# Rotary embedding on VectorE: one addition with a half-swapped operand in place of two half additions

**Trace summary.** The page is one execution under the profiler, slowest core; times in us unless marked ns, Lnnn a source line. Parts: engine busy times, 40 slices in busy tenths (PEclk is TensorE's granted clock), DMA queues, the critical chain, the costliest instruction groups (busy, mean ns, idle before and its releaser), DMA issues. The chain is left out here.

```text
span 1237.6 us, 28760 instructions
## 1 busy us (share of the span) xinstructions
PE 1091.7 (88%) x8044; PEld 777.2 (63%) x8044; DVE 996.4 (81%) x3180; ACT 682.5 (55%) x1713; POOL 327.6 (26%) x1025
## 2 busy tenths in 40 slices
PE   5999999999769999920498899999999999899998
PEld 4777878888644444400486555555555555699997
DVE  4899999999637769989634489999999998777774
ACT  1344443443334359989233277877877777544442
POOL 0124434344100000000000243444444443433330
PEclk9999999999779999965699899999999999899999
DMA  5111111110000004666100010000000000000000
GB/s 203 39 41 51 38 38 38 44 45 13 1 1 1 0 34 174 209 196 203 64 0 0 1 43 0 0 0 1 2 2 0 0 0 1 1 27 30 25 25 31
DMA packets 23721, 50.19 MB, mean 41 GB/s; under 512 B 3536, under 2 KB 8688, under 8 KB 23664
## 3 DMA queue, kind: packets, MB, share of 16 engines
q1 hardware_dynamic: 23664, 49.51, 12.2%
HBM read 32.72 MB, written 16.78 MB: 40 GB/s over the span
## 5 line engine op out<-in xcount | busy, mean ns | idle before, releaser
L1868 PE MATMUL down_out<-ffn_down,x_all 128*128 128x256 f32 x312 | 71.1, 391 | 70.6 <-ACT x_all L1852 70.6
L1868 PEld LDWEIGHTS down_out<-ffn_down,x_all 128*128 128x128 f32 x312 | 60.2, 196 | 81.7 <-ACT x_all L1852 71.9
L337 PE MATMUL patch_hy<-patch_w_patch,patch_patches 128*128 128x256 f32 x384 | 98.0, 408 | 8.7 <-DMA identity<-in_identity 8.0
L1151 PE MATMUL layer_pj<-ffn_gate,layer_xT 128*128 128x384 f32 x256 | 100.3, 514 | 1.4 <-ACT layer_xT L1227 1.4
L466 ACT ACTIVATE patch_probs<-patch_probs 128x512 f32<-128x512 f32 x64 | 40.3, 630 | 97.9 <-DVE patch_probs L592 97.9
L337 PEld LDWEIGHTS patch_hy<-patch_w_patch,patch_patches 128*128 128x128 f32 x384 | 75.1, 202 | 24.2 <-DMA identity<-in_identity 8.0
L1532 PE MATMUL wide_prod<-x_all,ffn_gate 128*128 (+1 forms) x192 | 83.9, 594 | 0.0
L1532 PE MATMUL wide_prod<-x_all,ffn_up 128*128 (+1 forms) x192 | 82.6, 592 | 0.0
L1233 ACT ACTIVATE layer_probs<-layer_sc 128x512 f32<-128x512 f32 x128 | 69.5, 595 | 1.9 <-PE layer_sc L1173 0.4
L441 ACT COPY patch_v_diag<-patch_v_rows 64x32 f32<-64x32 f32 x128 | 27.8, 218 | 69.0 <-PE patch_ao L376 62.2
L376 PEld LDWEIGHTS patch_ao<-patch_v_diag,patch_probsT 128*128 128x128 f32 x512 | 63.7, 196 | 2.6 <-ACT patch_probsT L461 0.6
(11 more groups left out here) (257 smaller groups left out, 2981.5 us busy)
## 6 DMA issues: line engine op xcount, KB each, us to landing
patch_patches<-in_patches SPq DMA_DIRECT2D x32, 384.0 KB, 3.0
up_rows_dram<-wide_magic_x SPq DMA_DIRECT2D x48, 256.0 KB, 2.0
x_all<-up_rows_dram SPq DMA_DIRECT2D x24, 512.0 KB, 4.4
out<-experts_result SPq DMA_DIRECT2D x32, 128.0 KB, 1.7
patch_w_patch<-in_w_patch SPq DMA_DIRECT2D x1, 768.0 KB, 5.2
patch_ffn_raw<-in_ffn_gate SPq DMA_DIRECT2D x1, 768.0 KB, 6.6
patch_ffn_raw<-in_ffn_up SPq DMA_DIRECT2D x1, 768.0 KB, 8.0
patch_ffn_raw<-in_ffn_down SPq DMA_DIRECT2D x1, 768.0 KB, 9.4
```

Of the source, the lines that this page charges most:

```text
L337: mm = pe.matmul(hy[:, 0:D], patches[:, s, c], w_patch[:, c], start=c == 0, stop=c == PC - 1)
L1151: mm = pe.matmul(pj[:, 0:QKV], xT[:, s, c], w_qkv[late][:, c], start=c == 0, stop=c == KC - 1)
L1868: mm = pe.matmul(out[:, s, 0:D], whole[:, s, c], w_down[:, c], start=c == 0, stop=c == FC - 1)
```

**Starting point.**

| what | value |
|---|---|
| median of 3 runs | 1238.44 us (1238.41 to 1239.97) |
| the profiled execution: its own time, its span | 1239.6 us, 1237.6 us |
| TensorE, VectorE, ScalarE, GpSimd busy | 88%, 81%, 55%, 26% of the span |
| 160 to 210 us (patch stage), of 50 us | TensorE 48.16, VectorE 46.52, ScalarE 21.36, GpSimd 19.62; clock 1.00 |
| 740 to 820 us (layer stage), of 80 us | TensorE 77.85, VectorE 76.28, ScalarE 63.78, GpSimd 34.39; clock 1.00 |
| 820 to 900 us (layer stage), of 80 us | TensorE 78.29, VectorE 75.55, ScalarE 63.98, GpSimd 34.81; clock 1.00 |

**Reference program.**

```python
def _rope(x, cos, sin):
    x0 = x[..., ::2]
    x1 = x[..., 1::2]
    r0 = x0 * cos - x1 * sin
    r1 = x0 * sin + x1 * cos
    return jnp.stack([r0, r1], axis=-1).reshape(x.shape)
```

**Modification.** In both stages the loop over the two halves `e`, with one addition of 128x160 each, becomes one addition of 128x320. Its second operand is the sine product with the axis of the halves read in reverse (a step of minus 8 elements between runs of 8). The addition raises the semaphore by 2, so that no count elsewhere changes.

```diff
@@ patch stage, rope
-                for e in range(2):
-                    nc.vector.tensor_tensor(qk[:, s, :, e], by_cos[:, :, e], by_sin[:, :, 1 - e], ALU.add).then_inc(rope_steps, 1)
+                nc.vector.tensor_tensor(qk[:, s], by_cos[:], by_sin[:, :, ::-1], ALU.add).then_inc(rope_steps, 2)
@@ layer stage, rope
-                for e in range(2):
-                    nc.vector.tensor_tensor(qk[:, s, :, e], by[:, 0, :, e], by[:, 1, :, 1 - e], ALU.add).then_inc(rope_steps, 1)
+                nc.vector.tensor_tensor(qk[:, s], by[:, 0], by[:, 1, :, ::-1], ALU.add).then_inc(rope_steps, 2)
```

**Forecast.** VectorE was taken to set the pace in the patch and layer stages; 4 us from the layer stage and 4 us from the patch stage, about 8 us in all, gave 1230.5 us, with a range of 1226 to 1236 us.

**Effect.** The edit hardly moved the run time (-0.41%).

With the change the kernel takes 1233.07 us (median of 20 runs, 1228.74 to 1236.04) against 1237.78 us before (20 runs, 1233.16 to 1241.26). The ratio is 0.9959, with a 95% interval of 0.9948 to 0.9970: about 5 us faster. The profiled execution of the changed kernel took 1235.65 us, with a span of 1233.6 us.

A forecast was written before the change was run, and what follows sets the result against it.

The forecast's parts named there:

- The layer term: Layer stage: one addition saves about 0.07 us on VectorE in each of 64 tiles, 4.5 us, counted as 4 us.
- The patch term: Patch stage: saving doubles beside GpSimd to about 0.15 us for some 24 tiles, 3.6 us, plus 0.5 us; about 4 us.
- The quiet tiles ahead of them: First eight patch tiles, without GpSimd beside VectorE: a saving of 0.5 us together.
- The strongest way to the other side: Both stages: negative-step read at half rate, addition 0.74 us for 0.48, adding 25 us, about 1263 us; slower overall had 0.07.
- The milder miss: TensorE or ScalarE, close behind VectorE, takes over and half the saving is lost, at 1234 us; no own chance given.

**Why the prediction was right in direction and range, and wrong in its parts.**

**Main cause.** The kernel got 5 us faster (ratio 0.9959) because a patch tile's rotary addition now waits for GpSimd once and not up to twice. While GpSimd quantises feed-forward weights (from tile 7's additions, at 86 us, to tile 30's), it works on SBUF in operations of 0.51 us. A VectorE addition with both operands in SBUF that finds one running ends only 0.17 us (160 elements) or 0.35 us (320) after that operation has ended. Tiles 8 to 28 went from 192.41 to 186.81 us. With GpSimd's operations cut to one element a partition, two additions and one took the same within 0.2 us over these tiles (182.23 and 182.03 us), and 1224.92 and 1223.37 us in all. The Trainium skill, "SBUF — State Buffer", section "Who interferes with whom", says that a VectorE instruction with two SBUF inputs and a GpSimd instruction that reads SBUF exclude each other for a whole instruction, the later one standing still, and that one with a single SBUF input, outside the modes that use both ports, does not take part. The trace agrees: the sine product, with one operand in PSUM, keeps its 0.48 us beside GpSimd.

**What was forecast.** 1230.5 us, with a range of 1226 to 1236 us: 4 us from the layer stage and 4 us from the patch stage. 1233.07 us came, inside the range. The direction was right; the gain was put at 8 us, and 4.7 us came. Neither term was right: in the two profiles the layer stage gave 1.0 us and the patch stage 7.9 us, some 1.1 us of them through a fall of the clock in the kernel before, and 4.9 us came back elsewhere. That the time fell inside the range is in part luck.

**The layer term failed.** It took the pair's hold of VectorE (0.48 us) less that of one instruction over 320 elements (0.41 us), 0.07 us a tile, for a gain of the tile. The hold did fall to 0.41 us. The Trainium skill, "Vector Engine (DVE) Microarchitecture Reference", section "Measured stream behaviour on trn2", puts the fixed cost of a VectorE instruction at about 75 ns, and these holds agree. What the forecast left out, and so put at nothing, is the start: the diff also turned two raises of the semaphore by 1 into one raise by 2, and the addition, which waits for its multiplication, then starts 0.92 us after the multiplication's start and not 0.85 us (medians of 64 tiles). From the multiplication's start to the copy behind the addition it is 1.32 us either way, and the layer stage's tiles 0 to 63 went from 349.86 to 348.86 us. With the raise set to 1 and the counts lowered, the start was 0.85 us again, the hold 0.41 us, and the kernel took 1225.84 us (ratio 0.9901); with two additions and the first one raising by 2, the start became 0.92 us, and the kernel took 1244.27 us (ratio 1.0047; of this last loss, 4.0 us in its profile lie in a stretch that the edit does not touch). So it is the raise by 2, and not the single addition or its operand. The traces show the step: with the raise by 2 the wait for the multiplication is a sequencer instruction of its own in all 64 tiles, 0.07 us ahead of the addition, where in the kernel before it is one in 14 tiles, whose additions start 0.94 to 0.96 us after the multiplication as against 0.83 to 0.86 us in the others.

**The patch term was mis-sized.** It saw that the pair took 0.99 us beside GpSimd and 0.48 us without, and read this as work drawn out to twice its length, with a saving of 0.15 us in some 24 tiles, 3.6 us. The rows show whole turns instead, so that what counts is how many instructions wait. In 13 of tiles 8 to 27 both half additions had waited, and the cycle became 0.40 to 0.43 us shorter; in the other 7 the first half addition had won its turn and GpSimd's operation had waited for it (0.69 us in place of 0.51), so that the pair had waited only once, and 0.01 to 0.03 us came off. That is 5.6 us over 20 tiles, 0.28 us a tile. The quiet tiles ahead of them, put at 0.5 us, gave 0.2 us.

**The negative step.** The strongest way to the other side was a half-rate read with the negative step, 0.74 us in place of 0.48 us and 1263 us in all. It did not come: the addition takes 0.49 us with the halves swapped and 0.49 us with the operand read straight on, and the kernel with the straight operand took 1231.37 us (ratio 0.9961).

**The milder miss**, that another engine takes over in the layer stage, was not what kept the gain away: in the changed kernel the time from the product to the copy did not shrink. With the raise set to 1 it did shrink by 0.07 us; then the tiles of the local attention got 0.06 us shorter each, but 20 tiles of the global attention took 108.19 us against 108.57 us, 0.02 us each. With two additions and a raise by 2 it grew by 0.07 us, and the layer stage took 349.34 us, no longer than the 349.86 us before. So the premise that a layer tile gains what its VectorE chain gains holds in part only; what else holds the tiles is open.

**What is left.** The profiled executions differ by 4.0 us although the patch and layer stages together got 8.9 us shorter, some 1.1 us of it through the clock; 2.5 us came back ahead of patch tile 1 and 2.0 us behind the last layer tile. Behind it, TensorE's granted clock stood near half for longer after a spell of idling. One profile of each kernel does not say how often that happens, so how the 4.7 us between the medians divide is not shown.

**What to carry to other kernels.**

Look for GpSimd operations on SBUF beside VectorE instructions with two SBUF operands: there a split instruction pays a wait for each part, and its cost must be read in the tile where GpSimd works, not in a quiet one. When two instructions are merged, lower the semaphore's counts to a raise by 1 rather than keep them with a raise by 2: here that alone was worth more than the change itself (0.9901 against 0.9959), in part because an earlier start also changed who came first at SBUF. An instruction's cost on its engine is start plus hold; a saving in the hold is real only if the distance from the instruction it waits for stays.

**What was not expected of the hardware.**

- A VectorE addition that waits for the instruction before it started 0.07 us later when it raised its semaphore by 2 in place of 1 (0.92 against 0.85 us after a 128x640 product's start, 0.58 against 0.51 us after a 128x320 one), with one addition as with two. Its wait then stood in a sequencer instruction of its own, 0.07 us ahead of it.
- A negative step over the halves, a third dimension and the heads in reverse cost nothing: 0.49 us for 128x320 in each, as for the straight operand.
- Which of VectorE and GpSimd waited was decided within 0.01 us: a lead of 0.01 us for GpSimd made the addition 0.85 us long, and with equal starts GpSimd's operation took 0.86 us. Starting the addition 0.07 us earlier thus took 3.8 us off 20 tiles, not 1.4 us.
